# Mixture stages in straight-line code, with two batches of 512 rows in flight, gate products ahead of the previous batch's low-rank end

### What does this kernel compute?

```python
def _L1_ffn_ref(x, weight, gate_w, lora_U, lora_V):      # lora_U is 8 x 16 x 256
    scaling = 1.0 / lora_U.shape[1]
    xt = x.reshape(-1, D_in)
    gate = jax.nn.softmax(xt @ gate_w.T, axis=-1)
    base = xt @ weight.T
    t = jnp.einsum('nh,erh->ner', xt, lora_U)
    lora = jnp.einsum('ne,eor,ner->no', gate, lora_V, t)
    return (base + scaling * lora).reshape(B, S, -1)
...
x = x + _L1_ffn_ref(_layernorm(x), ...)        # mixture, m1
x = x + _L1_attn_b_ref(_layernorm(x), ...)     # state space stage
x = x + _L1_ffn_ref(_layernorm(x), ...)        # mixture, m2
```

### What was edited?

The loop is unrolled over the eight batches. TensorE's order becomes: gate products of batch b, low-rank product of b-1, turns of b+1, base product of b, turn of the gated columns of b. ScalarE normalizes two batches ahead. `psB` holds two batches, two tiles to a bank, and the start flag is set only by the first product of a bank. VectorE adds two tiles of X in one instruction, takes the maxima and the shift of all four tiles in one each, and the statistics of a batch behind its two additions. What was one semaphore for the gate steps is several.

```diff
--- before.py
+++ after.py
...
-def at_batch(b2, u):
-    return lambda per, c: b2 * (2 * per) + (u * per + c)
...
@@ -445,128 +439,184 @@
 def mixture_stage(nc, core, mx, tag):
     with ExitStack() as ctx:
         ER = E_LORA * R_LORA
         G = E_LORA
         xn = core.sbuf(f"{tag}_xn", [P, TPB, D], ctx)
         xnT = core.sbuf(f"{tag}_xnT", [P, 2, KD, S], ctx)
-        gate = core.sbuf(f"{tag}_gate", [P, TPB, G], ctx)
-        gmax = core.sbuf(f"{tag}_gmax", [P, TPB], ctx)
+        gate = core.sbuf(f"{tag}_gate", [P, 2, 2, G], ctx)
+        gmax = core.sbuf(f"{tag}_gmax", [P, 2, 2], ctx)
         gsum = core.sbuf(f"{tag}_gsum", [P, TPB], ctx)
         tg = core.sbuf(f"{tag}_tg", [P, TPB, ER], ctx)
         tgT = core.sbuf(f"{tag}_tgT", [P, TPB * P], ctx)
         psT = [core.psum(f"{tag}_psT{i}", [P, 512], ctx) for i in range(2)]
         psG = core.psum(f"{tag}_psG", [P, 2, 512], ctx)
-        psB = core.psum(f"{tag}_psB", [P, TPB, 512], ctx)
...
-        pair = [psG[:, g, 0:2 * (ER + G)].rearrange("p (t n) -> p t n", t=2) for g in range(2)]
+        psB = core.psum(f"{tag}_psB", [P, 2, 2, 2, D], ctx)
+        sem = lambda n: core.sem(f"{tag}_{n}", ctx)
+        xn_done, tr_done, xnT_done, tg_ps, b_ps, max_done, shifted, exp_done = (
+            sem("xn_done"), sem("tr_done"), sem("xnT_done"), sem("tg_ps"), sem("b_ps"), sem("max_done"),
+            sem("shifted"), sem("exp_done"))
+        sum_done, inv_done, gate_done, tg_done, tgT_ps, tgT_done, y_ps, x_done = (
+            sem("sum_done"), sem("inv_done"), sem("gate_done"), sem("tg_done"), sem("tgT_ps"), sem("tgT_done"),
+            sem("y_ps"), sem("x_done"))
+        pair = psG[:, :, 0:2 * (ER + G)].rearrange("p g (t n) -> p g t n", t=2)
         block = ctx.enter_context(nc.Block())
         @block.scalar
         def _(act):
-            with act.Fori(0, B // 2) as b2:
...
+            def normalize(b):
+                if b:
+                    act.wait_ge(tr_done, KD * b)
+                for j in range(TPB):
+                    t = TPB * b + j
+                    nc.scalar.activation(xn[:, j, :], core.X[:, t, :], ACT.Identity, bias=core.shift[:, t:t + 1],
+                                         scale=core.rstd[:, t:t + 1]).then_inc(xn_done, 1)
+            def copy_turned(b):
+                for k in range(KD):
+                    act.wait_ge(tr_done, KD * b + k + 1)
+                    if b >= 2:
+                        act.wait_ge(b_ps, b - 1)
+                    nc.scalar.activation(xnT[:, b % 2, k, :], psT[k][:], ACT.Identity).then_inc(xnT_done, 1)
+            normalize(0)
+            copy_turned(0)
+            normalize(1)
+            for b in range(B):
+                act.wait_ge(shifted, b + 1)
+                nc.scalar.activation(gate[:], gate[:], ACT.Exp).then_inc(exp_done, 1)
+                if b + 1 < B:
+                    copy_turned(b + 1)
+                if b + 2 < B:
+                    normalize(b + 2)
+                act.wait_ge(tgT_ps, b + 1)
+                if b:
+                    act.wait_ge(y_ps, 2 * b)
+                nc.scalar.activation(tgT[:], psT[0][:], ACT.Identity).then_inc(tgT_done, 1)
         @block.tensor
         def _(pe):
+            def turn(b):
+                for k in range(KD):
+                    if b:
+                        pe.wait_ge(xnT_done, KD * (b - 1) + k + 1)
+                    if b >= 2 and k == 0:
+                        pe.wait_ge(tgT_done, b - 1)
+                    for j in range(TPB):
+                        if k == 0:
+                            pe.wait_ge(xn_done, TPB * b + j + 1)
+                        last = nc.tensor.transpose(psT[k][:, j * P:(j + 1) * P],
+                                                   xn[:, j, k * P:(k + 1) * P], core.ident[:])
+                    last.then_inc(tr_done, 1)
+            def gates(b):
+                pe.wait_ge(xnT_done, KD * (b + 1))
+                if b:
+                    pe.wait_ge(tg_done, 2 * b)
+                for j in range(TPB):
+                    for k in range(KD):
+                        last = nc.tensor.matmul(pair[:, j // 2, j % 2, :], xnT[:, b % 2, k, j * P:(j + 1) * P],
+                                                mx.tg[:, k, :], start=(k == 0), stop=(k == KD - 1))
+                last.then_inc(tg_ps, 1)
+            def base(b):
+                if b >= 2:
+                    pe.wait_ge(x_done, 2 * (b - 1))
+                for j in range(TPB):
+                    for k in range(KD):
+                        last = nc.tensor.matmul(psB[:, b % 2, j // 2, j % 2, :], xnT[:, b % 2, k, j * P:(j + 1) * P],
+                                                mx.base[:, k, :], start=(k == 0 and j % 2 == 0), stop=False,
+                                                skip_group_check=True)
+                last.then_inc(b_ps, 1)
+            def turn_gated(b):
+                pe.wait_ge(xnT_done, KD * min(b + 1, B - 1) + 1)
+                for j in range(TPB):
+                    pe.wait_ge(tg_done, 2 * b + j // 2 + 1)
+                    last = nc.tensor.transpose(psT[0][:, j * P:(j + 1) * P], tg[:, j, :], core.ident[:])
+                last.then_inc(tgT_ps, 1)
+            def low_rank(b):
+                pe.wait_ge(tgT_done, b + 1)
+                for j in range(TPB):
+                    last = nc.tensor.matmul(psB[:, b % 2, j // 2, j % 2, :], tgT[:, j * P:(j + 1) * P], mx.v[:],
+                                            start=False, stop=True, skip_group_check=True)
+                    if j % 2:
+                        last.then_inc(y_ps, 1)
             pe.wait_ge(mx.loaded, 64)
-            with pe.Fori(0, B // 2) as b2:
...
+            turn(0)
+            for b in range(B + 1):
+                if b < B:
+                    gates(b)
+                if b:
+                    low_rank(b - 1)
+                if b + 1 < B:
+                    turn(b + 1)
+                if b < B:
+                    base(b)
+                    turn_gated(b)
         @block.vector
         def _(dve):
-            with dve.Fori(0, B // 2) as b2:
...
+            def add_rows(b, h):
+                t = TPB * b + 2 * h
+                dve.wait_ge(y_ps, 2 * b + h + 1)
+                dve.wait_ge(xn_done, TPB * (b + 1))
+                nc.vector.tensor_tensor(core.X[:, t:t + 2, :], psB[:, b % 2, h], core.X[:, t:t + 2, :],
+                                        ALU.add).then_inc(x_done, 1)
+            def statistics(b):
+                for j in range(TPB):
+                    dve.wait_ge(x_done, 2 * b + j // 2 + 1)
+                    nc.vector.bn_stats(core.bn[:, TPB * b + j, :], core.X[:, TPB * b + j, :])
+            gate4 = gate[:].rearrange("p g t e -> p (g t) e")
+            for b in range(B):
+                dve.wait_ge(tg_ps, b + 1)
+                nc.vector.tensor_reduce(gmax[:], pair[:, :, :, ER:], AX.X, ALU.max).then_inc(max_done, 1)
+                dve.wait_ge(max_done, b + 1)
+                if b:
+                    dve.wait_ge(tg_done, 2 * b)
+                nc.vector.tensor_tensor(gate[:], pair[:, :, :, ER:], spread(gmax[:], [P, 2, 2, G], 3),
+                                        ALU.subtract).then_inc(shifted, 1)
+                if b:
+                    add_rows(b - 1, 0)
+                dve.wait_ge(exp_done, b + 1)
+                nc.vector.tensor_reduce(gsum[:], gate4, AX.X, ALU.add).then_inc(sum_done, 1)
+                dve.wait_ge(sum_done, b + 1)
+                nc.vector.reciprocal(gsum[:], gsum[:]).then_inc(inv_done, 1)
+                dve.wait_ge(inv_done, b + 1)
+                nc.vector.scalar_tensor_tensor(gate4, gate4, 1.0 / R_LORA, spread(gsum[:], [P, TPB, G], 2),
+                                               ALU.mult, ALU.mult).then_inc(gate_done, 1)
+                dve.wait_ge(gate_done, b + 1)
+                if b:
+                    dve.wait_ge(tgT_ps, b)
+                for h in range(2):
+                    nc.vector.tensor_tensor(
+                        tg[:, 2 * h:2 * h + 2, :].rearrange("p t (e r) -> p t e r", e=G),
+                        pair[:, h, :, 0:ER].rearrange("p t (e r) -> p t e r", e=G),
+                        spread(gate[:, h], [P, 2, G, R_LORA], 3), ALU.mult).then_inc(tg_done, 1)
+                if b:
+                    add_rows(b - 1, 1)
+                    statistics(b - 1)
+            for h in range(2):
+                add_rows(B - 1, h)
+            statistics(B - 1)
```

More of the change, by code:

```diff
@@ L497, in _ @@
         @block.tensor
         def _(pe):
-            pe.wait_ge(mx.loaded, 64)
-            with pe.Fori(0, B // 2) as b2:
[L501 to L530, removed]
@@ L532, in _ @@
+            pe.wait_ge(mx.loaded, 64)
+            turn(0)
[9 more added lines that the diff above has]
+                    turn_gated(b)
         @block.vector
         def _(dve):
-            with dve.Fori(0, B // 2) as b2:
[L535 to L569, removed]
```

### What did one profiled run look like?

One profiled execution on the slowest core, in us unless ns is written; L12 is line 12 of the kernel. 1 busy time (PEld: TensorE's weight loads), 2 busy tenths in 40 slices (PEclk: granted clock), 3 DMA queues, 4 the chain that ended last, 5 costly groups with the idle time before them and its releaser, 6 DMA issues. The chain is left out here.

```text
span 2945.9 us, 58444 instructions
## 1 busy us (share of the span) xinstructions
PE 2392.3 (81%) x20480; PEld 1630.9 (55%) x20480; DVE 1645.2 (56%) x4230; ACT 1368.9 (46%) x2101; POOL 1127.1 (38%) x1163
## 2 busy tenths in 40 slices
PE   5955566667998688888889888997897689999976
PEld 3534455555665255555545555665566556666655
DVE  4666777773112667767767643422443357677643
ACT  3531222223232287787768874420212357666633
POOL 3429999930000456756665550000660011221210
PEclk9977787887999699999989998997998889998999
DMA  4454444531000221111111101000000000000001
GB/s 140 149 171 134 127 135 143 160 89 38 1 1 15 66 63 57 51 58 46 52 54 53 47 29 36 1 1 2 0 1 8 26 1 1 0 0 0 1 1 57
DMA packets 158404, 148.16 MB, mean 50 GB/s; under 512 B 21168, under 2 KB 141104, under 8 KB 155120
## 3 DMA queue, kind: packets, MB, share of 16 engines
q1 hardware_dynamic: 138432, 105.51, 12.0%
q0 software_dynamic: 3456, 23.07, 2.3%
q10 hardware_dynamic: 16304, 16.83, 1.9%
HBM read 100.51 MB, written 40.63 MB: 48 GB/s over the span
## 5 line engine op out<-in xcount | busy, mean ns | idle before, releaser
L1503 POOL TENSOR_SCALAR a_dist<-a_dist,a_mq 128x512 f32<-128x512 f32 x512 | 355.5, 715 | 148.9 <-ACT a_mq L1456 148.9
L1541 DVE TENSOR_SCALAR_CACHE_REDUCE a_dist<-a_ring 128x512 f32<-128x512 f32 x512 | 332.3, 687 | 107.5 <-PE a_ring L1218 106.0
L1446 ACT ACTIVATE a_pT<-a_psT 128x1024 f32<-128x1024 f32 x256 | 258.0, 1023 | 118.7 <-PE a_psT L1230 111.9
L1230 PE MATMUL a_psT<-ident,a_dist 128*128 128x128 f32 x2048 | 274.4, 282 | 17.7 <-ACT a_pT L1446 17.7
L1440 ACT ACTIVATE a_dist<-a_dist 128x2048 f32<-128x2048 f32 x128 | 237.0, 1902 | 87.0 <-DVE a_dist L1541 86.7
L1230 PEld LDWEIGHTS a_psT<-ident,a_dist 128*128 128x128 f32 x2048 | 243.0, 146 | 49.7 <-issue 20.4
L1218 PE MATMUL a_ring<-a_stack 102*128 102x512 bf16 x512 | 188.9, 406 | 78.7 <-DVE a_dist L1541 34.6
L341 PE MATMUL f_psH<-f_xnT,bf_up 128*128 128x512 f32 x512 | 229.0, 605 | 1.5 <-ACT f_xnT L372 1.5
L351 PE MATMUL f_psY<-bf_down,f_h 128*128 128x256 f32 x1024 | 225.3, 381 | 1.6 <-ACT f_h L381 1.6
L402 DVE TENSOR_TENSOR X<-f_psY,X 128x256 f32<-128x256 f32 x64 | 27.2, 425 | 350.4 <-PE f_psY L351 350.4
L381 ACT ACTIVATE f_h<-f_psH,bf_bias_h 128x512 f32<-128x512 f32 x128 | 87.7, 685 | 284.5 <-PE f_psH L341 284.5
(11 more groups left out here) (364 smaller groups left out, 5275.6 us busy)
## 6 DMA issues: line engine op xcount, KB each, us to landing
a_stack<-a_parts_dram SPq DMA_DIRECT2D x384, 64.0 KB
a_parts_dram<-a_parts SPq DMA_DIRECT2D x32, 384.0 KB, 2.5
bf_w<-in_up_w_dram POOLq DMA_DIRECT2D x10, 1024.0 KB, 7.4
bf_w<-in_down_w_dram POOLq DMA_DIRECT2D x10, 1024.0 KB, 5.7
ds_nbg<-tok_nbk ACTq DMA_DIRECT2D x128, 64.0 KB
X<-in_x_dram SPq DMA_DIRECT2D x2, 2048.0 KB, 11.1
feat_v<-di_part SPq DMA_DIRECT2D x16, 256.0 KB, 2.6
tok_nbk<-di_nbk SPq DMA_DIRECT2D x16, 256.0 KB, 3.0
```

Source lines behind the costliest of these rows:

```text
L1230: last = turn(psT[:, u % 2, kb, q * P:(q + 1) * P], dist[:, g % 2, i, q, k * P:(k + 1) * P], core.ident[:])
L1446: a(pT[:, u // 2, u % 2], psT[:, u % 2], ACT.Exp).then_inc(exp_done, 1)
L1503: last = nc.gpsimd.tensor_scalar(d, d, -1.0, mq[:, g % 2, i, q:q + 1], ALU.mult, ALU.add)
L1541: ts(dist[:, gg % 2, i, q, :], ps[:], 1e-12, 3.0e38, ALU.max, ALU.min, accum_out=mq[:, gg % 2, i, q:q + 1]).then_inc(ring_out, 1)
```

### How fast was the old version?

| | before |
|---|---|
| median of 3 runs | 2937.15 us |
| the profiled execution | 2947.68 us, span 2945.9 us |
| busy TensorE / its weight loads / VectorE / ScalarE / GpSimd | 81% / 55% / 56% / 46% / 38% |
| mean granted TensorE clock | 0.902 |
| m1, start of the first `xn` to end of the last statistics | 2240.1 to 2337.4 us: 97.3 us |
| m2, the same | 2837.7 to 2931.6 us: 93.9 us |

### What was predicted before the run?

TensorE, waiting on ScalarE round trips, was taken to bound the mixture stages. Savings of 15 us in the second and 16 in the first stage, 31 in all, gave 2906 us, 8 times in 10 between 2894 and 2921.

### What happened to the run time?

Change in run time: -1.3%.

| | before | after |
|---|---|---|
| median | 2940.64 us (4 runs) | 2901.76 us (4 runs, 2899.57 to 2912.14) |
| ratio to before | | 0.9872, 95% interval 0.9828 to 0.9917 |
| span of the profiled execution | 2945.9 us | 2897.8 us |
| m1, end of `shift` to end of the last statistics | 99.27 us | 75.43 us |
| m2, the same | 95.82 us | 75.30 us |

The kernel is faster by 1.28% (0.83% to 1.72%), about 38 us; whether it is over 1% the interval leaves open. From here on a mixture stage is timed from the end of the instruction that makes `shift`, which ScalarE needs for the first `xn`, to the end of the stage's last statistics. In the two traces the two stages together went from 195.09 to 150.73 us, 44.4 us less; 3.7 us of the spans' difference lie ahead of the first stage, none between the two.

A forecast was written before the change was run, and what follows sets the result against it.

The forecast's parts named there:

- TensorE sets the pace and is made to wait for ScalarE: Mixture stages: TensorE busy 77.84 of 95.40 us, waiting 0.74 us for `xnT`, 0.69 for `tgT`, and at the loop's end.
- Only TensorE's own work remains: Steady mixture batches: 8.8 us instead of 10.94 each; seven periods save 15 us in each stage.
- the tails that overlap: Gated turn, low-rank product and turns, at most 0.60, 1.99 and 1.04 us, overlap; 9.04 us a batch taken as 8.8.
- The gate chain: VectorE's gate work, an addition now inside: about 3.5 us, hidden behind low-rank product, turns and base product, over 6 us.
- About 1 us is lost again in each stage: First batch overlaps nothing; the end pays one `tgT` trip and four statistics after the last addition: about 1 us back.
- The loop's ends add about 1 us: Mixture stages: a gain of about 1 us from the loop's ends, besides the steady periods.
- the average of 10.94 us a batch: Mixture stages before: two batches take 21.88 us from turn to turn, 10.94 each; base of the saving per period.
- TensorE may keep 2.4 GHz: First stage: two gate products ran at the lower clock; a TensorE waiting less may avoid that, worth 1 to 3 us.
- The way to the other side: Half of sixteen batches at 1.2 GHz under denser load: 8.6 us more each, 69 in all, kernel near 2975 us.

The follow-up runs named there:

- the kernel that was profiled twice: Changed kernel with each batch's low-rank product straight after its gated turn, not delayed; stages 81.85 and 81.94 us, then 82.07 and 81.95; ratio to before 0.9898.

### Why was the prediction right?

The forecast was 2906 us, a saving of 31 us of which 15 in one stage and 16 in the other; measured were 2901.76 us and about 38. The direction and the mechanism held, and the size was too small. That 2906 lies only 4 us off is in part luck: it was counted down from 2937.15 us, and with the fourth run the median of before became 2940.64; in the two stages the miss was 13 us.

The main cause: TensorE, which set the pace, no longer waits for ScalarE's copies, because work of a neighbouring batch stands in each wait. With TensorE put back into the old order, ScalarE with it, and everything else of the change kept, the two stages together, each from the end of `shift`, on which the first `xn` waits, to the last statistics, took 178.1 us against 150.7. That is 27.3 of the 44.4 us that the stages lost from one trace to the other; by the medians of the whole kernel it is 20.7 us. What the two engines' orders are worth one without the other, normalizing two batches ahead above all, was not tried. Writing out the loops, alone, gave 15.8 us in the stages (195.1 to 179.3) and 17 us in the whole kernel (ratio 0.9941). About 12 of the 15.8 come from the loops themselves: 7.7 us for six turns, 3.3 at the two entries, 1.1 at the two ends. The rest of the 44.4, about 5 us, is TensorE's clock, which was at the lower level for longer in the one trace of before. The merged VectorE instructions, the shared banks and the earlier normalization are left with nothing that can be seen.

Point by point:

- *TensorE sets the pace and is made to wait for ScalarE.* Right. After the change it is busy for 33.39 of 33.39 us in four steady batches.
- *Only TensorE's own work remains, taken as 8.8 us a batch.* The mechanism was right, the term mis-sized: 8.35 us. The sum of the groups' durations, 9.04 us at most, was shortened by a guess for the tails that overlap. By starts the groups take 1.86 us (gates), 1.72 (low-rank product), 0.88 (turns), 3.45 (base) and 0.44 us (gated turn). Seven periods in each of two stages make 6.3 of the 13 us by which the stages won more than forecast.
- *The gate chain, about 3.5 us, hides behind over 6 us.* Right: 3.1 us, with 3 us to spare. With VectorE's instructions back in small pieces the stages took 0.2 us more.
- *About 1 us is lost again in each stage, by a first batch that has nothing to overlap with and a longer end.* Wrong, 3 of the 13 us: the new order won 27.3 us, which is 14 times 1.95, so first batch and end cost nothing of it. From the start of the last low-rank product to the last statistics the second stage took 4.52 us before and 4.04 after; with only the loops written out it took 3.99, so that gain is the loop's.
- *The loop's ends add about 1 us.* This was the term with the least behind it. The turns of the loop were already inside the average of 10.94 us a batch, with half a turn too many: seven such periods hold 3.5 turns and the stage has three, 1.2 us too much in two stages. The table load ahead of the first `xn` was not seen: each stage got from `shift` to its first gate products 1.67 us sooner, 3.3 us in both against the 2 forecast.
- *TensorE may keep 2.4 GHz, worth 1 to 3 us, 1 of it in the sum.* It came to about 4.8 us in the two stages. Two gate products of the first stage had run at the lower clock, 3.3 us together, and the first base product of each stage partly so (4.46 and 4.33 us against 3.62 after the change). No gate product after the first batch's ran so in the changed kernel, nor in any of the six profiled executions of the experiments, whose loops were all written out, some of them with the old waits. So the change's order is not what it takes. Whether the loop brings the low clock on or the one trace of before had it by chance stays open; the second stage of that trace has the loop and no slow product.
- *The way to the other side, half of the batches at 1.2 GHz.* It did not come: the denser TensorE had a granted clock of 1.00 in the steady batches.

These differences add up: 6.3 us (periods), 3.2 (first batch and end), 1.3 (entry) and 3.8 (clock), less 1.2 (the turn counted too often), make 13.4.

The double buffer is a condition of the result that the prediction passed over. With `psB` for one batch only, as before the change, the new order took 170.0 us in the two stages, because the base product then came 1.2 us a batch later, behind VectorE's addition.

The 44.4 us of the traces and the 38 us of the medians agree within the interval of the ratio (24 to 51 us). Without the 4.8 us of the clock the traces give 39.6. The start of the first stage lay anywhere between 2223 and 2243 us in eight executions whose code up to there is the same.

### What carries over to other kernels?

Where one engine sets the pace and the trace shows it waiting for short copies on another, put a neighbour batch's work into each wait, and size what remains by the distance from start to start of its groups, not by their durations: that is the period one gets, here 8.35 us and not 9.04. Check that the buffers allow it: here room for a second batch in the same four PSUM banks was worth 19 of 44 us. Look at the head of every hardware loop for what straight code would do once, as the table load here. For a change of one per cent, time the stage in the trace: in the kernel that was profiled twice the stage repeated within 0.3 us, while its start in the whole kernel moved by 16. Before a small rest of such a comparison is given to a cause, compare the groups one by one: 1.2 us that seemed to belong to fewer VectorE instructions were one product at the lower clock.

### What did the runs show of the hardware?

- A wait costs more than the idle time that the timeline gives for it. TensorE's idle time shows as 0.74 us for `xnT` and 0.69 us for `tgT`, 1.43 together, yet a batch without them is 1.95 us shorter (10.30 to 8.35), and one of them alone costs 0.95 us (9.30 to 8.35). The rest lies on both sides of the wait. The group ahead of it no longer overlaps the next one: the turns take 1.04 us and not the 0.88 from start to start, the gated turn 0.60 and not 0.44. The product behind it takes about 0.1 us longer: 1.96 against 1.86 us from the start of the gate products to the next group's, 1.83 against 1.72 for the low-rank product.
- The hardware loop of these stages reloads ScalarE's activation table in every pass: four loads of 1.28 us in a stage, each before the pass's first `xn`, against one in straight code. The Trainium skill, "ScalarE activation tables: per-element evaluation and per-set limits", section "Table sets in the compiler and the runtime", says that the back end places the table loads per block; the traces agree. The Trainium skill, "ScalarE: Activation LUTs", section "What ACT_TABLE_LOAD costs", gives 1283 ns for the load and about 1380 ns of drain, 2.66 us in all. The load agrees, the drain does not show here: `xn` begins 0.02 us behind the load (2862.63 after 2861.33 + 1.28), and a turn of the loop costs 1.29 us. The page speaks of a switch to a different set. Switches between the exponential and the square root stand in the attention stage of the same trace, and show no drain either: an exponential ends at 1208.86 us, the load runs from 1208.89 to 1210.17, and the square root begins at 1210.18.
- The granted clock fell within the first stage of the kernel before although TensorE's longest idle time after the stage's first batch was 0.74 us: gate products that take 2.12 us at 2.4 GHz took 3.77 and 3.69 us at 2290.69 and 2314.23 us, at a granted clock of 0.53 and 0.55, each in the batch right after a turn of the loop. For 3 us ahead of each TensorE had only the eight turns of `xn` and waits (2287.71 to 2290.69 us). The same stands behind the first turn of the loop, but there, where gate products began at 2268.80 us, the clock stayed at 1.00, and so it did behind all three turns of the second stage's loop. Why it fell is not shown.
